# A relational graph layer: node input loaded and normalised in five chunks, and its ten root blocks divided 4 / 4 / 2 around the sort of the edges

## What was changed

x comes in five chunks of two blocks, each with a semaphore of its own, and ScalarE takes sums, means and squares chunk by chunk. The conversions `iota_k` and `iota_2` and the distances of groups 0 and 1 move from before the norms to between the root blocks. Root blocks 0 to 3 run ahead of the groups, 4 to 7 over the groups, one half in each pair of groups, and 8 and 9 behind the sort, ahead of the first tile's merge; the PSUM places of the products change with that. VectorE prepares one group instead of two ahead of the control data. The copy of the cell counts and the inverse counts move forward, to right after the sort. POOL stores blocks 8 and 9 after the first two gathers.

```diff
-    EARLY = 6
+    EARLY = 4
+    HELD = NB - 2
+    CHUNKS = NB // 2
...
-        def root_bank(b):
-            return psT[1] if b < EARLY and b % 2 == 0 else psY[0]
+        def root_place(b, h):
+            if b < EARLY:
+                bank = psT[1] if b % 2 else psY[0]
+            elif b % 2 and b < HELD:
+                return (psT[1], psY[1])[h][0:ND, BANK:BANK + HALF]
+            else:
+                bank = psY[1] if b == NB - 1 else psY[0]
+            return bank[0:ND, h * BANK:h * BANK + HALF]
...
@@ sync @@
-            for lo, hi in PARTS:
-                sp.dma_start(xt[lo:hi, :, :], nodes(x)[lo:hi, :, :]).then_inc(s_x, 16)
-            sp.wait_ge(s_x, 32)
+            for c in range(CHUNKS):
+                for lo, hi in PARTS:
+                    sp.dma_start(xt[lo:hi, 2 * c:2 * c + 2, :],
+                                 nodes(x)[lo:hi, 2 * c:2 * c + 2, :]).then_inc(s_x[c], 16)
+            for c in range(CHUNKS):
+                sp.wait_ge(s_x[c], 32)
...
@@ gpsimd @@
-            for b in range(NB):
+            def add_root(b):
                 pool.wait_ge(s_dev, b + 1)
...
+            for b in range(HELD):
+                add_root(b)
...
             for u in range(2):
                 gather_h(u, u)
+            add_root(HELD)
+            add_root(HELD + 1)
             pool.wait_ge(s_invst, 32)
...
@@ scalar @@
-            nc.scalar.copy(iota_k[:, :, :], iota_i[0:EP, 0:P].unsqueeze(2).broadcast_to((EP, P, K))
-                           ).then_inc(s_iotas, 1)
-            nc.scalar.copy(iota_2[:, :, :], iota_i[0:EP, 0:P].unsqueeze(2).broadcast_to((EP, P, 2))
-                           ).then_inc(s_iotas, 1)
-            act.wait_ge(s_dp1, 1)
-            distances(0)
-            in_block_onehots(0)
-            act.wait_ge(s_x, 32)
...
+            for c in range(CHUNKS):
+                act.wait_ge(s_x[c], 32)
+                for b in range(2 * c, 2 * c + 2):
...
             block_h(0)
-            distances(1)
-            in_block_onehots(1)
+            nc.scalar.copy(iota_k[:, :, :], iota_i[0:EP, 0:P].unsqueeze(2).broadcast_to((EP, P, K))
+                           ).then_inc(s_iotas, 1)
             dense_hi(0)
             block_h(1)
-            distances(2)
+            nc.scalar.copy(iota_2[:, :, :], iota_i[0:EP, 0:P].unsqueeze(2).broadcast_to((EP, P, 2))
+                           ).then_inc(s_iotas, 1)
+            act.wait_ge(s_dp1, 1)
+            distances(0)
+            in_block_onehots(0)
             for b in range(EARLY):
                 dense_hi(b + 1)
                 block_h(b + 2)
+                if b == 1:
+                    distances(1)
+                    in_block_onehots(1)
                 root_out(b)
+            distances(2)
...
             split_hi(lambda cs: wr[:, 1, 0, cs, :])
+            root_out(HELD)
+            root_out(HELD + 1)
...
@@ vector @@
-            for g in range(2):
-                row_onehots(g)
+            row_onehots(0)
             dve.wait_ge(s_sm, 9)
...
-            for g in range(2, GROUPS):
+            for g in range(1, GROUPS):
                 row_onehots(g)
...
             diagonal(1, 1)
+            V.tensor_copy(cnt[:, :, :], psY[1][0:ND, 0:NB * R].rearrange("p (b r) -> p b r", b=NB)).then_inc(s_cnt, 1)
...
             diagonal(2, 0)
+            dve.wait_ge(s_cnt, 1)
+            V.tensor_reduce(deg[:, 0, :], cnt[:, :, :], AX.X, ALU.add)
+            step(V.tensor_scalar(inv[:, :, :], cnt[:, :, :], 1.0, None, ALU.max))
+            V.tensor_scalar(deg[:, 0, :], deg[:, 0, :], 1.0, None, ALU.add).then_inc(s_deg, 1)
+            V.reciprocal(inv[:, :, :], inv[:, :, :]).then_inc(s_inv, 1)
             split_lo(lambda part, cs: wr[:, 1, part, cs, :], 0)
...
             tile_lo(0, 0)
-            step(V.tensor_copy(cnt[:, :, :], psY[1][0:ND, 0:NB * R].rearrange("p (b r) -> p b r", b=NB)))
-            V.tensor_reduce(deg[:, 0, :], cnt[:, :, :], AX.X, ALU.add)
-            step(V.tensor_scalar(inv[:, :, :], cnt[:, :, :], 1.0, None, ALU.max))
-            V.tensor_scalar(deg[:, 0, :], deg[:, 0, :], 1.0, None, ALU.add).then_inc(s_deg, 1)
-            V.reciprocal(inv[:, :, :], inv[:, :, :]).then_inc(s_inv, 1)
             every_pair(dve, pair, unpack)
...
@@ tensor @@
             for b in range(EARLY):
-                if b == EARLY - 1:
-                    tile_owners()
                 root_half(b, 0)
                 root_transpose(b + 1)
                 root_half(b, 1)
+            tile_owners()
...
+            root_half(HELD, 0)
+            pe.wait_ge(s_dev, HELD)
             for u in range(2):
                 broadcast_dst(u, u, psT[1][:, u * BANK:u * BANK + P])
+            root_half(HELD, 1)
+            for h in range(2):
+                root_half(HELD + 1, h)
             tile_merge(0, 0)
+            pe.wait_ge(s_dev, NB)
             every_pair(pe, pair, columns_done)
```

More of the change, by code:

```diff
@@ L65, in relational_gnn_kernel @@
     EPS = 1e-5
-    EARLY = 6
+    EARLY = 4
     K = 10
     GROUPS = ET // K
-    assert GROUPS * K == ET and GROUPS == 4 * (NB - EARLY)
+    HELD = NB - 2
+    assert GROUPS * K == ET and GROUPS // 2 == 2 * (HELD - EARLY)
+    CHUNKS = NB // 2
     SHARE_BITS = 11
@@ L204, in halves @@
             return ap.rearrange("p (h n) -> p h n", h=2)
-        s_edges, s_x, s_bias = sem("edges_loaded"), sem("x_loaded"), sem("bias_loaded")
+        s_edges, s_bias = sem("edges_loaded"), sem("bias_loaded")
+        s_x = [sem(f"x_loaded{c}") for c in range(CHUNKS)]
         s_iota = sem("iota_made")
@@ L222, in relational_gnn_kernel @@
         s_sum, s_mean, s_sq = sem("x_summed"), sem("x_means"), sem("x_squares_summed")
+        s_cnt = sem("cell_counts_copied")
         s_rootw, s_iotas = sem("w_root_loaded"), sem("repeated_iotas_made")
@@ L553, in _ @@
             nc.scalar.copy(same_run[:, :, :], run[:, :].unsqueeze(1).broadcast_to((EP, R, ET))).then_inc(s_runs, 1)
-            nc.scalar.copy(iota_k[:, :, :], iota_i[0:EP, 0:P].unsqueeze(2).broadcast_to((EP, P, K))
-                           ).then_inc(s_iotas, 1)
-            nc.scalar.copy(iota_2[:, :, :], iota_i[0:EP, 0:P].unsqueeze(2).broadcast_to((EP, P, 2))
-                           ).then_inc(s_iotas, 1)
-            act.wait_ge(s_dp1, 1)
-            distances(0)
-            in_block_onehots(0)
-            act.wait_ge(s_x, 32)
[L563 to L575, removed]
+            for c in range(CHUNKS):
+                act.wait_ge(s_x[c], 32)
+                for b in range(2 * c, 2 * c + 2):
+                    if b >= 2:
+                        act.wait_ge(s_sum, b - 1)
+                    nc.scalar.activation(ysb[b % 2][0:ND, :], xt[:, b, :], ACT.Copy,
+                                         accum_out=totals_x[:, b:b + 1]).then_inc(s_sum, 1)
+                act.wait_ge(s_sum, 2 * c + 2)
+                nc.scalar.mul(less_mean[:, 2 * c:2 * c + 2], totals_x[:, 2 * c:2 * c + 2], -1.0 / D).then_inc(s_mean, 1)
+                act.wait_ge(s_mean, c + 1)
+                for b in range(2 * c, 2 * c + 2):
+                    if b >= 2:
+                        act.wait_ge(s_sq, b - 1)
+                    nc.scalar.activation(h_t[b % 2][0:ND, :, :].rearrange("p c m -> p (c m)"), xt[:, b, :], ACT.Square,
+                                         bias=less_mean[:, b:b + 1],
+                                         accum_out=squares[:, b:b + 1]).then_inc(s_sq, 1)
             act.wait_ge(s_stats, 1)
@@ L597, in root_out @@
                 act.wait_ge(s_dprod, b + 1)
-                nc.scalar.activation(halves(acc[:, b, :]), product_view(root_bank(b), ND),
-                                     ACT.Copy).then_inc(s_dev, 1)
+                if EARLY <= b < HELD and b % 2:
+                    for h in range(2):
+                        last = nc.scalar.copy(acc[:, b, h * HALF:(h + 1) * HALF], root_place(b, h))
+                else:
+                    bank = psT[1] if b < EARLY and b % 2 else psY[1] if b == NB - 1 else psY[0]
+                    last = nc.scalar.activation(halves(acc[:, b, :]), product_view(bank, ND), ACT.Copy)
+                last.then_inc(s_dev, 1)
             block_h(0)
-            distances(1)
-            in_block_onehots(1)
+            nc.scalar.copy(iota_k[:, :, :], iota_i[0:EP, 0:P].unsqueeze(2).broadcast_to((EP, P, K))
+                           ).then_inc(s_iotas, 1)
             dense_hi(0)
             block_h(1)
-            distances(2)
+            nc.scalar.copy(iota_2[:, :, :], iota_i[0:EP, 0:P].unsqueeze(2).broadcast_to((EP, P, 2))
[3 more added lines that the diff above has]
+            in_block_onehots(0)
             for b in range(EARLY):
@@ L617, in _ @@
                 b = EARLY + i // 2
-                if i % 2:
-                    root_out(b)
-                elif b + 1 < NB:
+                if i % 2 == 0:
                     dense_hi(b + 1)
@@ L623, in _ @@
                         block_h(b + 2)
+                else:
+                    root_out(b)
```

(15 more changed lines are left out.)

## What the kernel has to compute

```python
h = jnp.maximum(_layernorm(x, axis=-1), 0.0)          # x: 1250 x 768
# 20000 edges, sorted by dst; 34 relations
seg = edge_type * n + dst
agg = segment_sum(h[src], seg, 34 * n)
cnt = segment_sum(ones, seg, 34 * n)
mean = agg.reshape(34, n, -1) / maximum(cnt, 1.0).reshape(34, n, 1)
h1 = einsum('rni,rio->no', mean, W_rel) + h @ W_root + b_rgcn
xw = h1 @ W_gcn
deg = segment_sum(ones, dst, n) + 1.0
dinv = rsqrt(deg)
norm = dinv[src] * dinv[dst]
out = segment_sum(xw[src] * norm[:, None], dst, n) + xw * (dinv * dinv)[:, None] + b_gcn
return x + out
```

## Baseline

| | before |
|---|---|
| median of 3 runs | 1677.23 us |
| profiled execution, its own time / span | 1678.17 / 1676.0 us |
| TensorE (PE) busy | 1530.9 us, 91% |
| VectorE (DVE) busy | 1089.8 us, 65% |
| ScalarE (ACT) busy | 527.1 us, 31% |
| GpSimd (POOL) busy | 928.8 us, 55% |
| mean DMA rate | 203 GB/s |

### Profiler output for the unedited kernel

How to read it: one execution, slowest core, us unless ns; L and a number is a source line. 1 busy time by engine, 2 the same in 40 slices (tenths; PEclk the granted TensorE clock), 3 DMA queues, 4 the chain that set the end, 5 groups by cost and what they waited for, 6 DMA issues and landing times.

```text
span 1676.0 us, 33623 instructions
## 1 busy us (share of the span) xinstructions
PE 1530.9 (91%) x8866; PEld 1349.5 (81%) x8867; DVE 1089.8 (65%) x2338; ACT 527.1 (31%) x629; POOL 928.8 (55%) x738
## 2 busy tenths in 40 slices
PE   0898849999999999999999999999999939799998
PEld 0566649999999999999999999999999939655554
DVE  8939866667666666666675555565556532388887
ACT  8447423343334333333433332332242202000000
POOL 0111136666566666666665676676667640377664
PEclk9999979999999999999999999999999969899999
DMA  7631058888888888788878788888888751489987
GB/s 211 175 74 22 16 154 231 221 207 205 246 200 204 225 224 206 200 234 220 206 202 245 199 207 238 230 207 241 214 213 229 183 118 57 159 304 305 311 304 258
DMA packets 103369, 339.64 MB, mean 203 GB/s; under 512 B 19460, under 2 KB 21371, under 8 KB 103334
## 3 DMA queue, kind: packets, MB, share of 16 engines
q0 software_dynamic: 63136, 229.68, 54.4%
q1 hardware_dynamic: 37379, 105.55, 18.9%
q10 hardware_dynamic: 2819, 4.01, 0.9%
HBM read 269.38 MB, written 73.63 MB: 205 GB/s over the span
## 4 chain that ended last, share of the span: by engine, by line
PE 66%; DMA 15%; DVE 7%; issue 5%; POOL 3%; ACT 3%; DVEq 1%; ACTq 0%; SPq 0%; POOLq 0%
PE psY L1133 13%; PE psY L1135 13%; PE psY L1134 13%; DMA node_sums<-y_out,sum_row 9%; PE psT L1237 8%; PE psY L1294 6%; DMA w_raw<-xw_rows,idx_xw 3%; PE psT L1294 3%; PE psY L1180 3%; PE psT L1223 2%; PE psT L1180 2%; DMA h_gathered_too<-h_rows,idx_src 1%; DMA x_nodes<-in_x_dram 1%; POOL invbuf L452 1%; DVE oh_c L899 1%
## 5 line engine op out<-in xcount | busy, mean ns | idle before, releaser
L1133 PE MATMUL psY<-w_ring,a_hi 128*128 (+1 forms) x1752 | 611.5, 349 | 0.0
L1135 PE MATMUL psY<-w_ring,a_lo 128*128 (+1 forms) x1752 | 589.3, 336 | 0.0
L1134 PE MATMUL psY<-w_ring,a_hi 128*128 (+1 forms) x1752 | 588.6, 336 | 0.0
L457 POOL DMA_INDIRECT node_sums<-y_out,sum_row x136 | 231.9, 1705 | 230.0 <-DVE sum_row L1012 165.3
L1133 PEld LDWEIGHTS psY<-w_ring,a_hi 128*128 128x128 f32 (+1 forms) x1752 | 332.3, 190 | 0.0
L1134 PEld LDWEIGHTS psY<-w_ring,a_hi 128*128 128x128 f32 (+1 forms) x1752 | 330.6, 189 | 0.0
L1135 PEld LDWEIGHTS psY<-w_ring,a_lo 128*128 128x128 f32 (+1 forms) x1752 | 329.5, 188 | 0.0
L648 ACT ACTIVATE y_out<-psY,invbuf 128x768 f32<-128x768 f32 x136 | 122.6, 902 | 622.1 <-PE psY L1135 433.8
L1023 DVE TENSOR_TENSOR a_lo<-psT,a_hi 128x768 fp32r<-128x768 f32 x137 | 131.0, 956 | 221.4 <-ACT a_hi L632 219.6
L1237 PE MATMUL psT<-same_dst,h_gathered 128*128 128x128 f32 x1644 | 215.3, 282 | 22.1 <-DVE h_gathered L993 9.1
L444 POOL DMA_INDIRECT h_gathered<-h_rows,idx_src x138 | 181.7, 1317 | 95.2 <-PE psT L1237 48.7
(11 more groups left out here) (226 smaller groups left out, 1474.0 us busy)
## 6 DMA issues: line engine op xcount, KB each, us to landing
w_raw<-in_L_gnn_W_rel_dram SPq DMA_DIRECT2D x34, 2304.0 KB
node_sums<-in_L_gnn_b_rgcn_dram SPq DMA_DIRECT2D x1, 3750.0 KB
x_nodes<-in_x_dram SPq DMA_DIRECT2D x1, 3360.0 KB
h_rows<-h_gathered ACTq DMA_DIRECT2D x10, 336.0 KB
xw_rows<-acc SPq DMA_DIRECT2D x10, 336.0 KB
out_dram<-acc SPq DMA_DIRECT2D x10, 336.0 KB
acc<-node_sums SPq DMA_DIRECT2D x4, 672.0 KB
w_raw<-xw_rows,idx_xw POOLq DMA_INDIRECT x162, 4.6
```

The source lines that it names most:

```text
L457: nc.gpsimd.indirect_dma_start(sum_dram, bass.IndirectOffsetOnAxis(sum_row[u][:, 0:1], 0), ysb[u][:, :], None, compute_op=ALU.add).then_in ...
L1133: mm(o, hi, w_hi(c, h), start=(c == 0), stop=False)
L1134: mm(o, hi, w_lo(c, h), start=False, stop=False)
L1135: last = mm(o, lo, w_hi(c, h), start=False, stop=(c == KC - 1))
```

## On the chip

Change in run time: -1.0%.

The changed kernel takes 1660.45 us (median of 4 runs, 1659.26 to 1661.28) against 1677.28 us before: a ratio of 0.990, 95% interval 0.9882 to 0.9917. That is less than 2%, but the difference of 16.8 us is clear of the noise. One of the four runs of the kernel before took 2256.2 us, far above its other three, and is left out of the ratio. The profiled execution took 1661.28 us, with a span of 1659.5 us against 1676.0.

A forecast was written before the change was run, and what follows sets the result against it. After the first 240 us TensorE is busy nearly without a gap, so a shifted start shifts the end. 1677 us, less 20.7 for the earlier sort, plus 2 taken back, gives 1658.5 us; forecast 1659 us, between 1651 and 1670.

The forecast's parts named there:

- the sort ends 20.7 us earlier: Counting sort: four root blocks instead of six ahead of the groups, so the sort ends near 189 instead of 209.70 us.
- The chunks bring about 1 us: Ahead of the norms: VectorE arrives only at 40.74 us without idling, so earlier squares save about the 1 us table load.
- The first root product 4 us earlier, and so group 2 near 89 us: Before the groups: distances leave the first block's path, product some 4 us earlier; VectorE starts group 2 from about 89 us.
- The groups take 100.2 us as before: Group 2 to the last group's end: still one root half per pair, so the 100.2 us stay.
- 2 us are taken back behind the sort: Third tile's gather: waits for the last root block's store, estimated 23 to 27 us after the sort, against 25.5 before.
- The first merge 4 to 5 us later, relative to the sort: Behind the sort: four root halves, 15.5 us, precede the first tile's merge, which began 12.2 us after the sort before.
- From the third tile on the time is fixed: After the first 240 us: TensorE is busy nearly without a gap, so a shifted start shifts the end by as much.

## Review

### Why the prediction was right, and where it was so by luck

The prediction was 1659 us, between 1651 and 1670; the kernel takes 1660.45 us, 16.8 us less than before. The main cause is that two root blocks, 8.4 us of TensorE's time each, no longer stand ahead of the sort's groups: with the roots put back at six ahead and four over the groups, everything else changed, the kernel took 1669.4 us, so the placing is worth 8.9 us of the 16.8. Two smaller causes make up most of the rest. The new PSUM places for the blocks over the groups gave about 3 us when put alone into the kernel before (1674.95 against 1677.91 us). Undoing the preparation (the chunks of x, the order on ScalarE, one group on VectorE ahead of the control data) cost 4.7 us (1665.2 us), in a run whose x also arrived some 2 us later. The three add up to 16.6 us, but with an uncertainty of some 2 us on each, and they are not independent: at the end of the sort they would make 14.5 + 4.2 + 5.6 = 24.3 us, where 21.3 us were won. What the early inverse counts do by themselves was not tried.

The prediction's sum had three parts: the sort ends 20.7 us earlier, 2 us are given back behind it, and the rest keeps its length (1677.23 - 20.7 + 2 = 1658.5 us). In the profiled executions 21.3 us were won up to the end of the sort, 6.3 us given back up to the third tile's gather, and 1.5 us won after it. The direction and the main term hold; that the total came within 2 us is luck in part, since two errors of 4 and 5 us cancelled ahead of the end of the sort, and the term behind it was too small by 4 us.

- **The chunks bring about 1 us.** Right, within the noise. VectorE reaches the norms at 40.95 us with the chunks and did so at 40.74 before; ScalarE is done with the squares ten microseconds earlier and waits 9.11 us. With x in one load the kernel took 1662.4 us, and its sort ended at 188.45 us instead of 188.37.
- **The first root product 4 us earlier, and so group 2 near 89 us.** The first half is right: 47.16 us instead of 51.26. Only part of it reached the groups. The second block waited for the first one's store (6.91 us) and then for the distances of group 0, which had moved there, so its product began at 58.78 us, and the four blocks ended at 84.20 us, 2.6 us earlier than before and not 4. Behind them come the small products for the control data and VectorE's copies of them, for which the prediction left no time: VectorE began group 1 at 86.64 us, where 83 had been said, and group 2 at 93.23 us. This term was too large by about 4 us.
- **The groups take 100.2 us as before.** Wrong by 5 us to the other side: 95.1 us. The prediction did not look at what TensorE waited for within the groups: 7.4 us for copies of the root block before, out of the one PSUM place that the blocks shared. With the new places alone in the kernel before, the stretch fell to 95.3 us. The two errors cancel, so that the sort ends at 188.37 us, where about 189 had been said.
- **2 us are taken back behind the sort.** The undersized term: 6.3 us. The prediction let the third tile's gather wait for the last root block's addition instead of the inverse counts, and put that, without a working, at 23 to 27 us after the sort; the gather came after 31.8. Two waits end there. The addition, issued at 205.13 us, took 14.2 us to land, so it was through 31.0 us after the sort; in the kernel before, the ten such additions took 10.3 to 12.1 us. The inverse counts, ready at 197.9 us, are stored by ScalarE only at 205.5 us, behind the last root block and the first tile, and take 14.01 us, with the next weights' load (issued at 202.97 us) and that addition under way. Before, the same store took 4.2 us; with the roots put back it took 7.18 us, 4.2 us behind the same load (2.9 us in the changed kernel) but with no such addition under way, so the load alone does not account for the 14 us. With the counts stored early nothing was gained (1663.0 us): the addition then held the gather by itself. With both waits off the kernel took 1653.9 us. The addition's wait was not taken off alone; the changed kernel's trace, where the counts land half a microsecond later than the addition, leaves nearly nothing to gain from that.
- **The first merge 4 to 5 us later, relative to the sort.** Nearly right: 15.6 us after the sort instead of 12.2, so 3.4 us later.
- **From the third tile on the time is fixed.** Good to 2 us in the changed kernel. From its rows' addition to the end of the span it took 1435.1 us before, 1433.2 us in the changed kernel and 1429.2 us with both waits off; that last execution was the fastest of its four, which spread over 5 us. What makes up these differences was not looked into, and 2 us of the 16.5 in the spans lie there.

On the slow landings, the Trainium skill, "DMA: Bandwidth & Descriptors", section "Issuing engines are not separate DMA queues", says that DMAs run on the same 16 engines and interleave, whichever engine issued them. The traces fit that: the store of the counts, issued by ScalarE, took 4.2 us nearly alone and 14.01 us with SyncE's load of 2304 KB and GpSimd's addition under way; and the gather of rows, 4.77 us in the changed kernel, took 11.52 us when it was moved up to 5.7 us behind that load and 3.6 us behind that addition. For the gather, no run separates the load's part from the addition's.

### What to carry to other kernels

Moving work from ahead of a bottleneck stage to behind it pays only as far as the first consumers behind it have slack: here moving the two root blocks won 14.5 us at the end of the sort and 8.9 us at the end of the program. Before giving such a move its price, look at every wait of the first instruction that the rest follows, not only at the one that came last: two waits of nearly equal length hide one another, and taking one off shows nothing (1663.0 us with one off, 1653.9 us with both off, 1660.45 us with neither). And a stage that seems bound by one engine's steady pace may hold waits of another engine that the same change removes; read the waits within the stage before carrying its length over.

### What the runs showed of the hardware

The first tile's twelve merge matmuls took 2.92 us before, at a mean granted clock of 0.57 from 222 to 226 us, so mostly at the lower of the two levels (1.2 GHz): TensorE had been busy for only 0.53 of the 12 us ahead of them. In the changed kernel the root halves keep it busy up to the merge, the granted clock is 1.00 from 192 to 206 us, and the same matmuls take 1.43 us. The windows (TensorE's busy time first, the granted clock behind the engines' columns, then the DMA share and GB/s), before and after:

```profile
210.00:222.00 12.00, 0.53 (x3) 0.32 (x3) 11.36 (x25) 3.88 (x2) 3.94 (x4) 0.57 0.59 163
222.00:226.00 4.00, 2.82 (x12) 2.53 (x12) 1.22 (x2) 0.80 (x1) 0.00 (x0) 0.57 0.97 312
```

```profile
192.00:204.00 12.00, 12.00 (x40) 6.94 (x39) 11.76 (x18) 1.36 (x2) 4.76 (x4) 1.00 0.61 166
204.00:206.00 2.00, 1.39 (x12) 1.20 (x11) 0.54 (x1) 1.33 (x2) 0.87 (x1) 1.00 0.90 203
```

The addition of a root block into DRAM, an indirect DMA of 125 rows of 768 floats that GpSimd issues, took 14.2 us to land behind the sort in the changed kernel and 13.4 us in the one that stores the inverse counts earlier; the wait for it, and not its 2 us of issue, is what it costs. Other traffic is not all of it: in the kernel before, the ten of them took 10.3 to 12.1 us, and the one issued at 134.48 us took 10.4 us while the DMA engines moved 25 GB/s (mean from 130 to 146 us). The gather of 128 such rows took 4.77 us in the changed kernel, and two later additions of 128 message rows in the kernel before, issued at 1049.72 and 1040.13 us, took 5.54 and 8.80 us. Why those of the root blocks are slower stays open.
